# An output image moved to another place in the last step, scales in two instructions, and the last image stored by halves

## The edit

In step 15 the output image is made on VectorE behind the third addition of an expert's part (in front of the clip of the hidden tile) and no longer behind the normalization of `u2`. A scale is computed as the reciprocal of (max + eps) / 128 and no longer as 128 times the reciprocal of (max + eps); the counts of its semaphores follow. In the tail the last image's second instruction (clip from below and addition) is cut in two, tiles 0 to 3 and 4 to 6, and each part has a store and a semaphore count of its own.

```diff
+SCALE_STEPS = 2
...
+        last_stored = sem("last_stored")
...
-                for i in range(GROUP):
+                for i in range(GROUP - 1):
                     sp.wait_ge(last_out_done, i + 1)
                     sp.dma_start(out_v[LAST - GROUP + i], last_y2[i][:, :, :]).then_inc(y2_free[i], 16)
+                for h, (t0, t1) in enumerate(HALF):
+                    sp.wait_ge(last_out_done, GROUP + h)
+                    sp.dma_start(out_v[LAST - 1][:, t0:t1, :], last_y2[GROUP - 1][:, t0:t1, :]).then_inc(last_stored, 16)
...
                 c = Count(dve, gscale_steps[i], groups_before)
-                c.done(v.tensor_scalar(gpe[i][0:parts, :], gall[i][0:parts, :], QEPS, None, ALU.add))
+
+                c.done(v.tensor_scalar(gpe[i][0:parts, :], gall[i][0:parts, :], QEPS, 1.0 / QB, ALU.add, ALU.mult))
                 c.wait()
-                c.done(v.reciprocal(grec[i][0:parts, :], gpe[i][0:parts, :]))
-                c.wait()
-                c.done(v.tensor_scalar(gscale[i][0:parts, :], grec[i][0:parts, :], QB, None, ALU.mult))
-                assert c.n == 3
+                c.done(v.reciprocal(gscale[i][0:parts, :], gpe[i][0:parts, :]))
+                assert c.n == SCALE_STEPS
...
                     add_expert(n, j, 1)
                     add_expert(n, j, 2)
+                if is_last(n, steady):
+                    for group, i in out_images(n, j, g, steady):
+                        out_shared(group, i)
                 if doing_b:
                     for f in images_f:
                         clip_h2(f, hq)
...
                 if is_last(n, steady):
                     ln_apply(4, u2, b)
-                    for group, i in out_images(n, j, g, steady):
-                        out_shared(group, i)
...
-                dve.wait_ge(gscale_steps[1], 3 * GROUPS)
-                for i in range(GROUP):
+                dve.wait_ge(gscale_steps[1], SCALE_STEPS * GROUPS)
+                for i in range(GROUP - 1):
                     image_out(GROUPS - 2, i, last_y2[i], tokens[i], last_out_done)
+                y = last_y2[GROUP - 1]
+                v.tensor_scalar(y[:, :, :], y[:, :, :], gscale[1][0:TP, 0:1], CLIP, ALU.mult, ALU.min).then_inc(out_steps, 1)
+                dve.wait_ge(out_steps, LAST - GROUP)
+                for t0, t1 in HALF:
+                    v.scalar_tensor_tensor(y[:, t0:t1, :], y[:, t0:t1, :], -CLIP, tokens[GROUP - 1][:, t0:t1, :], ALU.max,
+                                           ALU.add).then_inc(last_out_done, 1)
```

More of the change, by code:

```diff
@@ L220, in metaformer @@
         gpe = [sb(f"gpe{i}", [128, 1]) for i in range(2)]
-        grec = [sb(f"grec{i}", [128, 1]) for i in range(2)]
         gscale = [sb(f"gscale{i}", [128, 1]) for i in range(2)]
@@ L460, in _ @@
             for i in range(GROUP):
-                sp.wait_ge(y2_free[i], 16 * GROUPS + 16)
+                sp.wait_ge(y2_free[i], 16 * GROUPS + (16 if i < GROUP - 1 else 0))
+            sp.wait_ge(last_stored, 32)
             sp.wait_ge(rest_stored, 16)
@@ L967, in y2_scale @@
                     if i == 0:
-                        act.wait_ge(gscale_steps[1], 3 * group + 3)
+                        act.wait_ge(gscale_steps[1], SCALE_STEPS * group + SCALE_STEPS)
                     nc.scalar.mul(y2[i][:, :, :], y2[i][:, :, :], gscale[1][0:TP, 0:1]).then_inc(y2_scaled, 1)
@@ L1014, in step @@
                     if images_f and j == 2:
-                        act.wait_ge(gscale_steps[0], 3 * g)
+                        act.wait_ge(gscale_steps[0], SCALE_STEPS * g)
                     for f in images_f:
@@ L1120, in tail @@
                     nc.scalar.copy(qs[:, hcols(h)], bank[0:CH, 0:hwidth(h)]).then_inc(qs_ready, 1)
-                act.wait_ge(gscale_steps[0], 3 * GROUPS)
+                act.wait_ge(gscale_steps[0], SCALE_STEPS * GROUPS)
                 last_gelus(0)
@@ L1129, in tail @@
                 last_gelus(2)
-                act.wait_ge(gscale_steps[1], 3 * GROUPS - 3)
+                act.wait_ge(gscale_steps[1], SCALE_STEPS * GROUPS - SCALE_STEPS)
                 for i in range(GROUP):
@@ L1313, in scale_out @@
                 dve.wait_ge(gall_ready[1], group + 1)
-                group_scale(1, TP, GROUP * group)
+                group_scale(1, TP, SCALE_STEPS * group)
             def image_out(group, i, y, tokens, done):
@@ L1398, in step @@
                     dve.wait_ge(gall_ready[0], g)
-                    group_scale(0, 128, 3 * g - 3)
+                    group_scale(0, 128, SCALE_STEPS * g - SCALE_STEPS)
                 if not steady and n == -1:
@@ L1560, in tail @@
                 dve.wait_ge(gall_ready[0], GROUPS)
-                group_scale(0, 128, 3 * GROUPS - 3)
+                group_scale(0, 128, SCALE_STEPS * GROUPS - SCALE_STEPS)
                 y2_read(f, y2[2], GROUPS - 2, 0, yp[0])
```

## The computation

```python
def _quantize_activations_groupwise(x):
    n = x.shape[0]
    gs = n // NUM_GROUPS          # 16 // 5 = 3
    xq = jnp.zeros_like(x)
    for g in range(NUM_GROUPS):
        ag = x[g * gs:(g + 1) * gs]
        gamma = jnp.max(jnp.abs(ag))
        xq = xq.at[g * gs:(g + 1) * gs].set(jnp.clip(ag * QB / (gamma + EPS), -QB + EPS, QB - EPS))
    return xq
...
h = _bitlinear(x, W1, b1)
h = jax.nn.gelu(h, approximate=False)
out = _bitlinear(h, W2, b2)
...
t = t + _L1_ffn_ref(...)          # the block's input is added
```

## The kernel as it stood

| | |
|---|---|
| time, median of three runs (lowest to highest) | 778.91 us (777.21 to 779.56) |
| the profiled execution's own time | 777.91 us |
| its span, first to last instruction | 775.9 us |
| TensorE busy, matmuls | 756.9 us, 98% |
| VectorE busy | 682.4 us, 88% |
| ScalarE busy | 523.3 us, 67% |
| GpSimd busy | 187.7 us, 24% |
| chain of work that ended last, by engine | PE 86%, DVE 9%, issue 2%, POOL 1%, ACT 1% |

### Its profile

How to read it: one execution, slowest core, us unless ns; L and a number is a source line. 1 busy time by engine, 2 the same in 40 slices (tenths; PEclk the granted TensorE clock), 3 DMA queues, 4 the chain that set the end, 5 groups by cost and what they waited for, 6 DMA issues and landing times.

```text
span 775.9 us, 16916 instructions
## 1 busy us (share of the span) xinstructions
PE 756.9 (98%) x6351; PEld 720.7 (93%) x6351; DVE 682.4 (88%) x1797; ACT 523.3 (67%) x1393; POOL 187.7 (24%) x175
## 2 busy tenths in 40 slices
PE   9999999999999999999999999999999999999984
PEld 4899999999999999999999999999999999999984
DVE  7878889999999899898989989899998989974887
ACT  2667585867759495684948668495775948668571
POOL 4221221412131221312123121321413123121125
PEclk9999999999999999999999999999999999999997
DMA  6000000000000000000001000000100000000004
GB/s 155 1 2 1 3 15 2 16 2 18 1 17 2 17 1 2 16 1 18 16 2 32 1 17 17 18 16 3 32 1 18 16 17 18 1 9 9 5 13 110
DMA packets 29583, 12.82 MB, mean 17 GB/s; under 512 B 28892, under 2 KB 29373, under 8 KB 29502
## 3 DMA queue, kind: packets, MB, share of 16 engines
q1 hardware_dynamic: 29502, 11.74, 6.3%
HBM read 6.92 MB, written 4.82 MB: 15 GB/s over the span
## 4 chain that ended last, share of the span: by engine, by line
PE 86%; DVE 9%; issue 2%; POOL 1%; ACT 1%; DMA 0%; DVEq 0%; POOLq 0%
PE yp L615 30%; PE hp L519 9%; PE hp L520 8%; PE hp L521 8%; PE aux L581 6%; PE aux L536 5%; PE aux L542 4%; PE aux L510 4%; DVE den L1329 2%; PE aux L575 2%; PE aux L576 2%; PE yp L473 2%; PE aux L530 1%; PE aux L562 1%; DVE ln_st L1148 1%
## 5 line engine op out<-in xcount | busy, mean ns | idle before, releaser
L615 PE MATMUL yp<-w2s,h 128*112 128x96 f32 x2688 | 323.2, 260 | 1.6 <-DVE ratio L1332 1.6
L903 ACT ACTIVATE h<-hp 128x448 f32<-128x448 f32 (+1 forms) x384 | 193.6, 504 | 187.9 <-PE hp L521 184.1
L615 PEld LDWEIGHTS yp<-w2s,h 128*112 128x112 f32 x2688 | 304.1, 178 | 6.5 <-DVE ratio L1332 2.7
L1638 POOL TENSOR_TENSOR ln_rstd<-ln_var,minus_half 112x7 f32<-112x7 f32 x63 | 112.0, 1777 | 404.8 <-DVE ln_var L1167 404.8
L519 PE MATMUL hp<-uh,w1h 97*128 97x448 f32 (+1 forms) x384 | 163.2, 425 | 0.0
L1197 DVE SCALAR_TENSOR_TENSOR conv<-xpad,taps,conv 96x784 f32<-96x784 f32 x124 | 127.7, 1030 | 3.9
L520 PE MATMUL hp<-ul,w1h 97*128 97x448 f32 (+1 forms) x384 | 130.9, 341 | 0.0
L521 PE MATMUL hp<-uh,w1l 97*128 97x448 f32 (+1 forms) x384 | 130.5, 340 | 0.0
L914 ACT ACTIVATE part<-yp,gates 112x96 f32<-112x96 f32 x448 | 117.3, 350 | 0.4 <-PE yp L615 0.4
L1278 DVE TENSOR_TENSOR tok<-tok,part 112x384 f32<-112x384 f32 (+1 forms) x128 | 68.6, 536 | 29.9 <-ACT part L914 29.0
L521 PEld LDWEIGHTS hp<-uh,w1l 97*128 97x128 f32 x384 | 72.1, 188 | 3.2
(11 more groups left out here) (196 smaller groups left out, 1182.8 us busy)
## 6 DMA issues: line engine op xcount, KB each, us to landing
tok<-in_x_dram SPq DMA_DIRECT2D x16, 294.0 KB, 3.0
out_dram<-y SPq DMA_DIRECT2D x12, 294.0 KB, 2.9
out_dram<-u SPq DMA_DIRECT2D x2, 294.0 KB, 3.2
w_raw<-in_L_ffn_w_dram SPq DMA_DIRECT2D x1, 576.0 KB
w2s<-in_L_ffn_w_dram SPq DMA_DIRECT2D x1, 576.0 KB, 5.2
kst<-in_const_dram SPq DMA_DIRECT2D x1, 531.0 KB, 4.2
b_raw<-in_L_ffn_b_dram SPq DMA_DIRECT2D x21, 1.5 KB
out_dram<-x SPq DMA_DIRECT2D x1, 294.0 KB, 2.9
```

The lines of the kernel that those rows point to most:

```text
L615: last = mm(yp[seg % 2][0:TP, i * CH:(i + 1) * CH], hbuf[k % 4][:, i * TP:(i + 1) * TP], w2s[:, e, c, :], start=(c == 0 and i == 0), stop= ...
L903: nc.scalar.activation(hbuf[k % 4][:, 0:wd], hp[k % 3][:, 0:wd], ACT.Gelu).then_inc(gelu_done, 1)
L1638: gp.tensor_tensor(rstd[k][:, :], var[k][:, :], minus_half[:, :], ALU.pow).then_inc(rstd_ready[k], once)
```

## On the chip

The changed kernel took 776.42 us (median of 13 runs, 775.26 to 780.45) and the kernel before, run beside it, 778.21 us (777.21 to 779.56). The forecast counted from the 778.91 us of three runs of the kernel before; the 13 runs here give 778.21. The profiled execution took 775.49 us, its span 773.6 us (kernel before: 777.91 and 775.9). These two executions lie 2.3 us apart (spans), somewhat more than the medians: their mean granted clock was 0.996 and 0.995, and of the 13 executions of the changed kernel the five at 0.995 or above took 775.26 to 775.50 us, the others, at a lower mean clock, 776.21 to 780.45. Busy times hardly moved: TensorE 755.5 us, VectorE 680.9 us.

The account below looks back on a forecast made before the run. TensorE was taken to set the pace overall (busy 98%), VectorE to lead where the change acts. Image 0.56, scales 0.2 and last store 0.25 us sum to 1.0 us (0.13%), giving 777.9 us, range 776.5 to 779.3.

Parts of the forecast that it names:

- The image: End of step 15: moved from 734.48 to 712.2 us into VectorE's idle time, 0.56 of 1.4 us come back.
- The last scale of the tail: Tail behind the last product: one instruction fewer; it alone of three stands alone on the chain, 0.2 us.
- the other two there: Tail's first and second scales: hidden by ScalarE's copies and by TensorE respectively, so no gain counted.
- The last store in halves: End of tail: first half released some 0.4 us earlier, but the last image waits for the one before; 0.25 us.
- the first sentence: Whole program: TensorE sets the pace, busy 98%; the change acts where VectorE leads, from about 729 us and in the tail.
- The strongest way to the other side: Last store: second small store starts only behind the first with its own fixed cost, some 1.2 us, giving 779.4 us.

## Afterwards

### Why the prediction fell short

The forecast was 777.9 us with a range of 776.5 to 779.3; the kernel took 776.42. Direction and the class "within 0.3%" (0.23%) held; the size did not, 1.8 us where 1.0 us was forecast. Of the 1.5 us between the two times, 0.7 is no fault of the reasoning: the forecast counted from 778.91 us, and the kernel before took 778.21 us beside the changed one. The other 0.8 us is gain that the forecast did not see.

Where the forecast looked, its mechanism held nearly throughout, and one term was too small. The image, moved into VectorE's idle time in step 15, was to bring 0.56 us, limited by the high half of the next tile, which ScalarE makes and VectorE needs for its low half: the low half waits 0.61 us for ScalarE now, and the gain was 0.52 us. The last scale of the tail was to bring 0.2 us and brought 0.19, and the other two there were hidden as forecast: with the two-instruction scales alone VectorE is 0.2 us further ahead behind each of them, and that lead is gone where it next takes over ScalarE's or TensorE's result (at 750.3 and 763.4 us of the kernel before). The last store in halves was to bring 0.25 us and brought some 0.4 to 0.5: the stores of the last five images do run back to back, as read, but the term, for a last store that waits for its predecessor rather than for the addition, was sized at about half of what was measured. Why it is more was not isolated. SyncE's final wait for the store fell from 3.0 to 2.2 us and the last full slices of the transfers moved 216 to 246 GB/s in place of 195 to 210. With the scales put back to three instructions, the image and the store alone took 777.9 us against 778.74 (ratio 0.9990, 0.9982 to 0.9999), 0.8 us less. That this equals the sum of their two terms (0.81 us) is in part luck: the interval is 0.1 to 1.4 us, and in that run's trace the two parts come to 0.54 and 0.53 us.

The step that failed is the first sentence, "over the whole program TensorE sets the pace (busy 98%), but the change acts where VectorE leads the chain", from about 729 us on. From it followed that only the three scales of the tail were counted; the scales of steps 5 to 14 were given no term at all. Seven of them stand there, one in step 5 and two in each later group of three steps, and they are the main cause of what was missed: **the two-instruction scales alone, image and store as before, took 777.26 us against 778.74 (ratio 0.9984, 0.9975 to 0.9992), 1.25 us less by the ratio**, and of that only some 0.2 us falls in the tail. VectorE's instructions run in order, and each scale stands in front of work that TensorE waits for. The scale at the end of step 7 and the one at the start of step 8 delay the normalized tile and the convolution of step 8: the product of the tile started 0.41 us behind the product in front of it and now starts 0.20 us behind it, that of the convolution 0.26 and now 0.16 us. The chain of waits stays with TensorE there, as these waits are a few tenths of a microsecond each or less; its share of 86% for TensorE says who ended most steps, not that VectorE had time to spare.

That it was the scales and not the shorter instruction stream was tested by putting one idle memset back for each instruction missing in the steps, in a place where VectorE waits anyhow, to the kernel before with the short scales alone. It still took only 777.16 us against 778.74, and its lead over the kernel before (how much earlier the same instruction of VectorE starts) grew by 0.19 or 0.20 us at each of the seven scales, 1.35 us in all. In the changed kernel the lead in step 15, where the image had saved nothing yet, was 1.17 us: some 0.17 us of the first scale's gain was lost again in step 5, where VectorE waits 0.58 us for TensorE and not 0.40, and of VectorE's extra waits of 0.35 us, which the last section describes, three went while three others came.

The strongest way to the other side, that the second small store starts only behind the first with a fixed cost of its own (some 1.2 us, for which no row was given), did not happen: the half of 168 KB landed 2.6 us and that of 126 KB 2.8 us after its issue, where the whole image in front of them took 3.1 us, and the span ended 0.4 to 0.5 us earlier behind the last addition.

### What to carry to other kernels

A busy share of 98% and a chain that names one engine do not clear the others: look at start-to-start distances of that engine's instructions where it takes over another's tile, because waits of 0.2 us do not show as idle time when its ends are modelled. Count every place where a shared helper runs, not only those near the change's headline; a saving of 0.19 us at eight places (seven in the steps, one in the tail) was worth more than each of the two larger edits, the image with 0.52 us and the store with 0.4 to 0.5. And when two versions differ by one instruction on an engine, compare the same waits in both traces before the difference is put down to the instruction itself.

### What was not expected of the hardware

VectorE shows an extra wait of about 0.35 us at places that are 128 of its instructions apart in the trace's own count. It costs nothing where VectorE's instruction in front is still running: at number 703 of the kernel before, a reciprocal, the instruction starts 0.09 us before the one in front of it ends. Where VectorE has just waited for another engine, its next instruction starts some 0.35 us late: the addition behind the first window ratio in step 6 started 0.45 us behind ScalarE's product in the kernel before and 0.10 us behind it in the changed one. Not every such delay reaches the kernel's time: in step 11 of the kernel before the instruction at 536.90, number 1471, waits 0.78 us for TensorE where the kernel with the idle memsets waits 0.49, and 4 us later, behind a wait for ScalarE, the loss has been made good. One idle memset more in the prologue removed three such waits from the chain and took the kernel from 778.74 to 777.77 us (ratio 0.9987, 0.9979 to 0.9996).

That the wait is for a block of instructions is the reading that fits, not one that was isolated. In the stretch from 306 to 312 us of the kernel before, the transfers are two of instructions; the second of them, 0.01 MB on queue 14, is in the slice that starts 0.9 us behind the late addition:

```profile
GB/s 0 0 0 0 0 0 0 0 0 0 0 109 0 0 0 0 0 0 0 0 0 0 0 0 0 0 55 0 0 0 0 0 0 0 0 0 0 0 0 0
...
q8 instruction: 1, 0.02, 1.1%
q14 instruction: 1, 0.01, 0.3%
```

The whole span has 30 such transfers of 8 KB on this queue (0.25 MB), and behind each of the six late additions, three in the kernel before and three in the changed one, one starts 0.7 to 0.95 us later.

The Trainium skill, "Runtime: NRT & Kernel Launch", section "Instruction fetch mechanics", says that an engine streams its instructions in blocks of 16 KiB, 256 instructions, while it runs the block before, and that crossing a boundary is mostly hidden. The traces here agree that most of the places cost nothing, and differ in the distance, 128 instructions, and in that the cost shows where the engine was waiting; the measurement decides.
